# One pool of seven PSUM banks, and a short path for the first group's q

## What was changed

The three-bank ring and the two pairs become one tensor of seven banks. The planner picks a bank, or two neighbouring ones for "max", "qab" and "o_sel" jobs, by when each is free in its model, and TensorE waits for the job that held the bank before. Batch 0 (the diff's words call it batch 1) gets a new projection "q0ab" of the first group's 32 columns alone, as four row blocks of 256 tokens, with tables, selectors and split steps of its own on VectorE and ScalarE. Batch 0's k_split goes from GpSimd to VectorE and ScalarE, and its full q_split from VectorE to GpSimd (ScalarE keeps steps 1 and 3). The constants come in more and smaller loads, and the planner's parameters and order constraints are set anew.

```diff
-S_RING = 3
-SIDE_PAIRS = 2
+BANKS = 7
...
-DVE_JOBS = ("max", "qab", "kv", "f", "o_sel")
+DVE_JOBS = ("max", "qab", "kv", "q0ab", "f", "o_sel")
...
-    return [("kv", b), ("qab", b, 0), ("qab", b, 1)]
+    return [("kv", b)] + [("q0ab", b)] * (b == 0) + [("qab", b, 0), ("qab", b, 1)]
...
     if kind == "q_sel":
-        return [("q_split", b, r, 4) for r in range(2)]
+        return [("q0_split", b, 4)]
+    if kind == "q0_split":
+        return [("q0_split", b, e[2] - 1) if e[2] else ("q0ab", b)]
...
-    return {("qab", 0, 1): [("q_split", 0, 0, 0)], ("kT", 0, 0): [("q_split", 0, 1, 1)],
-            ("kT", 0, 1): [("q_split", 0, 0, 3)], ("q_split", 0, 0, 2): [("q_split", 0, 1, 0)],
-            ("q_sel", 0, 1, 0): [("max", 0, 0, 5)], ("x_stats", 1, 1): [("max", 0) + divmod(STATS1_AFTER, len(MAX_JOBS))],
+    first_max = lambda i: ("max", 0) + divmod(i, len(MAX_JOBS))
+    return {("qab", 0, 0): [("k_split", 0, 4), ("q0_split", 0, 4)], ("kT", 0, 1): [("q_sel", 0, 0, 1)],
+            ("q_sel", 0, 1, 0): [first_max(5)],
+            ("x_stats", 1, 0): [first_max(STATS0_AFTER)], ("x_stats", 1, 1): [first_max(STATS1_AFTER)],
...
+def banks_of(e):
+
+    if e[0] in ("max", "qab", "o_sel"):
+        return 2
+    return int(e[0] in ACT_JOBS or e[0] in DVE_JOBS)
...
+    def banks_ready(self, n):
+
+        if n == 1:
+            return min(self.bank_free)
+        return min(max(pair) for pair in zip(self.bank_free, self.bank_free[1:]))
+
+    def take_banks(self, n, t):
+
+        free = self.bank_free
+        if n == 2:
+            i = min(range(BANKS - 1), key=lambda i: (max(free[i], free[i + 1]), i))
+            return i, i + 1
+        t = max(t, min(free))
+        return max((i for i in range(BANKS) if free[i] <= t),
+                   key=lambda i: (min(free[max(i - 1, 0):i] + free[i + 1:i + 2]), i)),
...
-            cost[n] = c + WAIT * wait + SWITCH_COST * change
+            cost[n] = c + WAIT * wait + SWITCH_COST * change + CHANGE_COST.get((self.mode, shape_of(e)), 0)
...
-DVE_LEAD, ACT_LEAD, PV_LEAD, PV_SETS, SMALL_LEAD, LATE_LEAD = 1200, 1500, -500, 100, 0, 1000
+DVE_LEAD, ACT_LEAD, PV_LEAD, PV_SETS, SMALL_LEAD, LATE_LEAD = 2000, 1500, 500, 100, 500, 1000
...
-AHEAD = {"act": 500, "dve": 0, "pool": 500, "sp": 200}
+AHEAD = {"act": 0, "dve": 0, "pool": 500, "sp": 1000}
...
-SWITCH, SWITCH_COST = 105, 1
-NEAR, FEED, PV_RANK, SMALL_RANK = 100, 500, 0, 350
-X_GATE, X1_AFTER, STATS1_AFTER = -2, 16, 23
+SWITCH, SWITCH_COST = 105, 3
+NEAR, FEED, PV_RANK, SMALL_RANK = 250, 500, 0, 350
+STATS0_AFTER = 16
+X_GATE, X1_AFTER, STATS1_AFTER = -1.5, 16, 27
...
+CHANGE_COST = {(64, 128): -500, (128, 128): -200, (32, 32): 500}
...
-        score_ps = pb("score_ps", [P, S_RING, HALF])
-        side_ps = pb("side_ps", [P, SIDE_PAIRS, 2, HALF])
+        ps_banks = pb("ps_banks", [P, BANKS, HALF])
...
-            return score_ps[:, plan.n["slot", e] % S_RING, 0:n]
+
+            return ps_banks[:, plan.banks[e][0], 0:n]
...
+            def banks_free(e):
+
+                for old in plan.held[e]:
+                    if old[0] in ACT_JOBS:
+                        pe.wait_ge(slot_done, upto("slot", old))
+                    else:
+                        pe.wait_ge(pair_done, upto("pair", old))
...
-                    for n in range(3):
-                        for r in range(2):
-                            pe.wait_ge(q_split_steps[r], 5 * b + (2, 4, 5)[n])
-                        last = nc.tensor.matmul(ps, sel[rows, T_Q + n * P:T_Q + (n + 1) * P],
-                                                q_parts[rows, n, i * HALF:(i + 1) * HALF], start=n == 0, stop=n == 2)
+                    for r in range(2):
+                        for n in range(3):
+                            col = ((2 * i + r) * 3 + n) * P
+                            last = nc.tensor.matmul(by_tile(ps)[:, r::2, :], q0_pick[rows, col:col + P],
+                                                    by_tile(q0_parts[rows, n, :]), start=n == 0, stop=n == 2)
                     last.then_inc(slot_ready, 1)
+                elif kind == "q0ab":
+                    ps = take_pair(e)[:, 0, :]
+                    for n in range(2):
+                        for j in range(4):
+                            last = nc.tensor.matmul(ps[32 * j:32 * j + 32, n * QUARTER:(n + 1) * QUARTER],
+                                                    w[:, W_Q0 + 32 * n:W_Q0 + 32 * (n + 1)],
+                                                    xnT[:, j * QUARTER:(j + 1) * QUARTER], start=True, stop=True)
+                    last.then_inc(pair_ready, 1)
...
+                elif kind == "q0ab":
+                    dve.wait_ge(q0_tables_loaded, 16)
+                    dve.wait_ge(pair_ready, upto("pair", e))
+                    for n, (dst, table) in enumerate(((q0_a, q0_cos), (q0_b, q0_sin))):
+                        last = nc.vector.tensor_tensor(dst, pair_of(e)[:, 0, n * QUARTER:(n + 1) * QUARTER], table, ALU.mult)
+                    last.then_inc(pair_done, 1)
...
-                elif kind == "q_split" and e[1] > 0 and e[3] in (0, 2, 4):
+                elif kind == "q_split" and e[3] in (0, 2, 4):
                     _, b, r, i = e
                     if i == 0:
                         pool.wait_ge(pair_done, upto("pair", ("qab", b, r)))
```

More of the change, by code:

```diff
@@ L41 @@
 W_O, W_R, W_K, W_VF, W_MU = 296, 424, 552, 680, 808
-W_COLS = 810
-C_ID, C_EPS, C_COS, C_SIN, C_KCOS, C_KSIN = 0, 128, 129, 641, 1153, 1281
+W_Q0 = 810
+W_COLS = 874
+C_ID, C_EPS, C_KCOS, C_KSIN, C_COS, C_SIN = 0, 128, 129, 257, 385, 897
 C_PICK = 1409
 C_COLS = 1473
-T_ID, T_ROW, T_MASK, T_Q = 0, 128, 256, 320
-T_COLS = 704
+T_ID, T_ROW, T_MASK = 0, 128, 256
+T_COLS = 320
+QUARTER = S // 4
+PICKS = 12 * P
 BLOCKS = ((0, 4), (4, 8), (4, 6), (6, 8))
@@ L214, in streams @@
         "k": [("k_split", b, i) for i in range(5)] + [("kT", b, h) for h in range(2)],
+        "q0": [("q0_split", b, i) for i in range(5)] * (b == 0),
         "q sel": [("q_sel", b, h, i) for h in range(2) for i in range(2)] * (b == 0),
@@ L305, in needs @@
         "x_load": lambda: [("x_norm", b - 1, e[2])],
-        "x_stats": lambda: [("x_load",) + own] + [("q_split", 0, r, 4) for r in range(2)] * (b == 1),
+        "x_stats": lambda: [("x_load",) + own],
         "x_rstd": lambda: [("x_stats",) + own],
@@ L310, in needs @@
         "kv": lambda: both + [("k_split", b - 1, 4), last_pv(b - 2, 3, 1)],
+        "q0ab": lambda: both,
         "qab": lambda: both + [("q_split", b - 1, e[2], 4)],
@@ L369, in steps @@
     if kind == "k_split":
-        return [("pool", ((750, 900, 680, 880, 750) if b == 0 else (400, 550, 430, 550, 560))[e[2]], 80)]
+        if b == 0:
+            return [("act", 480, 180) if e[2] in (1, 3) else ("dve", 240, 150)]
+        return [("pool", (400, 550, 430, 550, 560)[e[2]], 80)]
+    if kind == "q0_split":
+        return [("act", 350, 180) if e[2] in (1, 3) else ("dve", 350, 150)]
     if kind in BULK:
@@ L378, in steps @@
     if kind == "q_sel":
-        return [("pe", 660 if e[2] + e[3] else 300, 200), EVICT]
+        return [("pe", 660, 200), EVICT]
     if e == ("x_load", 0, 0) or e == ("x_load", 0, 1):
@@ L386, in steps @@
             return [("act", 520, 180)]
-        return [("dve", (620, 0, 850, 0, 850)[e[-1]], 150)] if b == 0 else [("pool", 1220, 80)]
+        return [("pool", 1220, 80)]
     share = 1.0
@@ L416 @@
     "kv": [("pe", 1800, 250), ("dve", 600, 150)], "kT": [("pe", 400, 200), EVICT], "qab": [("pe", 1800, 250), ("dve", 1200, 150)],
+    "q0ab": [("pe", 800, 250), ("dve", 800, 150)],
     "prepare": [("pool", 200, 200)],
@@ L437, in __init__ @@
         self.done = {}
-        self.pair_free = [0.0] * SIDE_PAIRS
-        self.slot_free = [0.0] * S_RING
-        self.pairs = self.slots = 0
+        self.bank_free = [0.0] * BANKS
+        self.banks = {}
         self.units = self.sets = self.n_warm = 0
@@ L465, in ready @@
             t = max(t, self.done[norm])
[L466 to L469, removed]
+        n = banks_of(e)
+        if n:
+            t = max(t, self.banks_ready(n))
+            if e[0] == "unit" and UNITS[e[3]][2] == 0:
+                t = max(t, sorted(self.bank_free)[1] - EARLY)
         if e[0] == "unit":
-            if UNITS[e[3]][2] == 0:
-                t = max(t, self.slot_free[(self.slots + 1) % S_RING] - EARLY)
             if first_of_set(e[3]) and self.sets >= P_RING:
@@ L486, in take @@
         t = self.ready(e)
+        n = banks_of(e)
+        if n:
+            self.banks[e] = self.take_banks(n, t)
         for engine, time, tail in steps(e):
@@ L501, in take @@
             t = start + time + tail
[L502 to L507, removed]
+            if engine == ("dve" if e[0] in DVE_JOBS else "act"):
+                for bank in self.banks.get(e, ()):
+                    self.bank_free[bank] = t
             if e[0] in ("o_copy", "o_part") and engine == "act":
@@ L570, in warm @@
```

(133 more changed lines are left out.)

4 lines of the change are left out of this document (3 added, 1 removed).

## The computation

```python
# x: (4, 1024, 128); H = 16 heads, HD = 8; k and v have one head, shared by all
xn = layernorm(x)
q = rope((xn @ wq.T).reshape(b, s, H, HD).transpose(0, 2, 1, 3))
k, v = rope(xn @ wk), xn @ wv
scores = einsum('bhqd,bkd->bhqk', q, k) / sqrt(HD)      # causal: -inf above the diagonal
att = einsum('bhqk,bkd->bhqd', softmax(scores), v)
x = x + layernorm(att.transpose(0, 2, 1, 3).reshape(b, s, D) @ wo.T)
xn = layernorm(x)
xr, xk = (mu * xn + (1 - mu) * shifted(xn) for mu in (mu_r, mu_k))
x = x + layernorm(sigmoid(xr @ W_r.T) * (relu(xk @ W_k.T)**2 @ W_v.T))
```

## The kernel as it stood

| what | value |
|---|---|
| median of 3 runs | 504.46 us (501.4 to 504.47) |
| the profiled execution | 504.72 us, its span 503.0 us |
| PE busy | 482.3 us, 96% |
| DVE busy | 414.1 us, 82% |
| ACT busy | 397.5 us, 79% |
| POOL busy | 289.1 us, 57% |
| dummy products into out_ps | 228, 31.5 us busy |
| dummy products into score_ps | 82, 13.1 us busy |

### One profiled run, no edit

One profiled execution on the slowest core, in us unless ns is written; L12 is line 12 of the kernel. 1 busy time (PEld: TensorE's weight loads), 2 busy tenths in 40 slices (PEclk: granted clock), 3 DMA queues, 4 the chain that ended last, 5 costly groups with the idle time before them and its releaser, 6 DMA issues.

```text
span 503.0 us, 13778 instructions
## 1 busy us (share of the span) xinstructions
PE 482.3 (96%) x5276; PEld 217.8 (43%) x5276; DVE 414.1 (82%) x752; ACT 397.5 (79%) x858; POOL 289.1 (57%) x465
## 2 busy tenths in 40 slices
PE   8999999999999999999999999999999999999985
PEld 6554533344334543443445443354443434343454
DVE  3799788899898988889898989889889989815475
ACT  2323478868898799899898888898899898989943
POOL 1206444364417799698547899839248882596030
PEclk9999799999999999999999999999999999999999
DMA  5180100065200001445010002454100020001000
GB/s 191 38 185 12 45 3 14 12 169 114 48 15 13 13 12 46 104 121 127 15 34 14 12 6 56 107 117 82 41 8 23 14 66 7 7 13 54 1 21 23
DMA packets 23217, 25.17 MB, mean 50 GB/s; under 512 B 3952, under 2 KB 16496, under 8 KB 23152
## 3 DMA queue, kind: packets, MB, share of 16 engines
q1 hardware_dynamic: 19456, 22.46, 18.6%
q10 hardware_dynamic: 3696, 1.84, 1.2%
HBM read 11.44 MB, written 8.39 MB: 39 GB/s over the span
## 4 chain that ended last, share of the span: by engine, by line
PE 77%; DVE 10%; ACT 8%; issue 3%; DMA 1%; ACTq 0%; POOL 0%; DVEq 0%
PE out_ps L1137 28%; PE score_ps L1116 17%; PE side_ps L1158 12%; ACT probs L1290 6%; DVE neg_part L1442 4%; PE side_ps L1231 3%; PE score_ps L1256 3%; PE out_ps L1189 3%; DVE neg_max L1442 2%; PE score_ps L1269 2%; PE side_ps L1198 2%; PE side_ps L1163 2%; PE side_ps L1256 1%; ACT o_out L1297 1%; PE score_ps L1170 1%
## 5 line engine op out<-in xcount | busy, mean ns | idle before, releaser
L1290 ACT ACTIVATE probs<-score_ps 128x512 f32<-128x512 f32 (+2 forms) x640 | 314.5, 559 | 50.0 <-PE score_ps L1116 44.3
L1442 DVE TENSOR_REDUCE neg_part<-side_ps 128x2 f32<-128x1024 f32 (+7 forms) x256 | 240.6, 985 | 26.7 <-PE side_ps L1158 24.7
L1137 PE MATMUL out_ps<-probs,v 128*32 128x256 f32 (+1 forms) x2560 | 181.9, 369 | 4.3 <-ACT o_out L1297 3.3
L1116 PE MATMUL score_ps<-qs,k 51*128 51x512 bf16 (+2 forms) x640 | 140.9, 364 | 2.9 <-ACT probs L1290 2.0
L1158 PE MATMUL side_ps<-k,qs 48*128 48x512 bf16 (+7 forms) x768 | 131.1, 320 | 2.0 <-DVE neg_part L1442 1.0
L1545 POOL TENSOR_SCALAR_AFFINE_SELECT probs<-probs 128x512 f32<-128x512 f32 x128 | 80.6, 639 | 88.2 <-ACT probs L1290 84.7
L1442 DVE TENSOR_REDUCE neg_max<-side_ps 128x2 f32<-128x128 f32 (+7 forms) x128 | 91.7, 753 | 10.5 <-PE side_ps L1163 9.4
L1116 PEld LDWEIGHTS score_ps<-qs,k 51*128 51x128 bf16 x640 | 43.6, 93 | 103.5 <-ACT probs L1290 70.2
L1137 PEld LDWEIGHTS out_ps<-probs,v 128*32 128x32 f32 x2560 | 54.9, 108 | 62.9 <-issue 40.1
L1158 PEld LDWEIGHTS side_ps<-k,qs 48*128 48x128 bf16 x768 | 38.7, 94 | 51.5 <-DVE neg_part L1442 20.1
L1163 PE MATMUL side_ps<-sel 64*128 64x64 bf16 x512 | 56.5, 190 | 0.0
(11 more groups left out here) (112 smaller groups left out, 474.1 us busy)
## 6 DMA issues: line engine op xcount, KB each, us to landing
qs<-q_rows_dram SPq DMA_DIRECT2D x16, 288.0 KB, 4.6
att<-o_out SPq DMA_DIRECT2D x124, 32.0 KB
q_rows_dram<-q_parts SPq DMA_DIRECT2D x8, 384.0 KB, 3.6
q_rows_dram<-q_parts SPq DMA_DIRECT2D x8, 256.0 KB, 4.3
xres<-x SPq DMA_DIRECT2D x4, 512.0 KB, 4.1
xin<-x ACTq DMA_DIRECT2D x7, 256.0 KB, 4.1
out<-xn SPq DMA_DIRECT2D x7, 256.0 KB, 2.3
qs<-q_rows_dram SPq DMA_DIRECT2D x12, 96.0 KB, 2.1
```

The lines of the kernel that those rows point to most:

```text
L1116: nc.tensor.matmul(take_slot(e, n * width), k[rows, b % 2, kt * P:(kt + 1) * P], queries(b, rows, g, q, r, n, width), start=True, stop=True)\
L1137: last = nc.tensor.matmul(out_ps[32 * j:32 * j + VW, at + c0:at + c1], v[:, b % 2, kt, :], probs[:, set_of(end) % P_RING, n * width + c0:n ...
L1290: nc.scalar.activation(probs[:, set_of(e) % P_RING, at:at + n * width], slot_of(e, n * width), ACT.Exp, scale=SCALE).then_inc(slot_done, 1)
L1442: nc.vector.tensor_reduce(out=dst.rearrange("p (a t) -> p a t", a=2)[:, :, t % 8], in_=pair_of(e)[:, :, 0:k1 - k0], axis=mybir.AxisListTyp ...
```

## Measured

Faster: a run takes 1.6% less time than it did.

The kernel went from 503.63 us (median of four runs, 501.4 to 504.47; one of them was taken beside the changed kernel) to 495.77 us (median of four, 493.57 to 495.89): ratio 0.9842, 95% interval 0.9809 to 0.9874.

A forecast was written before the change was run, and what follows sets the result against it. The prediction took TensorE as the bound in the long middle, busy 427.74 of 440.00 us, so an earlier start reaches the end. Sum: 504.5 - 4.5 (opening) - 4 (shared banks) = 496 us, range 488 to 504.

The forecast's parts named there:

- The opening: Run's start, up to the first row-maximum product: first maximum starts near 18.7 us instead of 23.16 us, 4.5 us gained.
- The middle: Long middle, where TensorE is the bound: seven banks given out one by one recover 4 us of dummies and idle time.
- some 21 us of dummies and idle time on TensorE: Long middle: 8.6 us of dummies and 12.3 us idle on TensorE, of which the shared banks should recover part.
- both rings seldom stood full: PSUM banks in the middle: given, with unchanged products, as reason for taking only 4 us.
- the 8.6 us of dummies: TensorE in the long middle: dummy products said to run while a bank was awaited, 8.6 us.
- The late q of the other groups: Batch 1's full q, split on GpSimd at 1157 ns a step: later groups' q some 6 us later, counted as nothing.
- The strongest way to the other side: TensorE waits where evictions run later than modelled: 10 ns for some 900 jobs, 9 us; 505 or 509 us; over 1% slower 0.09.

## Afterwards

### Why the total was right, and what its parts were worth

**The main cause.** The gain comes from the shared pool of seven banks together with planner parameters that suit it. Without the new opening they took the kernel to 497.17 us beside 504.93 us (ratio 0.9837, 0.9802 to 0.9871), while the whole change stands at 0.9842 (0.9809 to 0.9874). What the pool does is seen in the products of the unit jobs on TensorE. Neighbouring unit jobs take their operands from partitions 0 to 50 and 64 to 114, and the traces show many such pairs started at once. Of the 640 products, 210 started within 0.05 us of the one before them in the kernel before, and 251 in the changed kernel. With the changed kernel's very order of jobs, but banks handed out by rings, it was 214, and the kernel took 526.11 us; there the rule for the banks is the only difference. The same products keep TensorE busy for 140.9 us before, for 141.2 us in that order with rings, and for 126.2 us with the pool:

```profile
L1116 PE MATMUL score_ps<-qs,k 51*128 51x512 bf16 (+2 forms) x640 | 140.9, 364 | 2.9 <-ACT probs L1290 2.0
L1195 PE MATMUL ps_banks<-qs,k 51*128 51x512 bf16 (+2 forms) x640 | 141.2, 364 | 8.2 <-ACT probs L1377 4.4
L1185 PE MATMUL ps_banks<-qs,k 51*128 51x512 bf16 (+2 forms) x640 | 126.2, 361 | 0.4
```

What kept pairs apart shows at the weight loads of these products (PEld), which come just before them: the idle time there that ended with one of ScalarE's exponentials, the reads that free a unit's bank, was 70.2 us before and 28.1 us after.

```profile
L1116 PEld LDWEIGHTS score_ps<-qs,k 51*128 51x128 bf16 x640 | 43.6, 93 | 103.5 <-ACT probs L1290 70.2
L1185 PEld LDWEIGHTS ps_banks<-qs,k 51*128 51x128 bf16 x640 | 39.1, 94 | 71.6 <-ACT probs L1367 28.1
```

How much of these 15 us reaches the end is not shown, and the pool alone is not enough: with it, the opening of before and the change's exact parameters 246 products started so and took 128.3 us, and yet that kernel took 518.35 us. On VectorE the work on the row maxima is the same, but its idle time in front of them falls from 37.2 us to 31.2 us, and the stretch from the first product for a maximum to the last join of maxima from 418.4 us to 411.3 us. The Trainium skill, Perfetto Trace Analysis, section Optimization Strategy, says that a gap that keeps coming back on the engine that should be saturated can mean that there is not enough PSUM for the next tile. This case agrees in part: VectorE's repeated waits for the products of the maxima shrank (24.7 us in 55 waits and 9.4 us in 28 before), though the number of banks stayed the same and only the rule by which they are handed out changed; but TensorE, the busiest engine, stood idle for only 2.0 us ahead of the products for the maxima before.

**The opening, sized at 4.5 us.** As a size of the start it was right: the first product for a maximum moved from 23.16 us to 18.80 us, where 18.7 us was forecast; 0.3 us of that is the first load of x, which landed earlier in this execution (4.16 us, 4.46 us before). As a term of the sum it was too large. With the new opening alone (rings and parameters of before) the kernel took 500.83 us beside 503.26 us, 2.6 us by the ratio (1.2 to 3.9). On top of the pool nothing is left that these runs resolve: 0.9842 against 0.9837, with either interval about 1.7 us wide to each side, and two planner parameters that differ. Yet 40 dummy products of 4.37 us in front of the first selection cost the changed kernel 3.1 to 3.9 us. So most of a start that moves under a fixed order does reach the end. That a plan made for the later start wins back what it lacks (408.1 us between first maximum and last join, 411.3 us in the changed kernel) is the likely reading, not a shown one; but the sum of two gains, each made with its own plan, does not hold.

**The middle, sized at 4 us.** The forecast was that the pool would recover part of some 21 us of dummies and idle time on TensorE, "since both rings seldom stood full and the products themselves stay the same". The size came near: the pool brought 5.1 us on top of the new opening alone (500.83 us to 495.77 us), 7.8 us without it, and 4.4 us in the account of the changed kernel's trace (7.1 us between first maximum and last join, less 2.7 us behind it, 61.4 us before and 64.1 us after; without the new opening 10.3 us less 3.9 us). The way there was another. Between first maximum and last join TensorE's idle time rose from 7.8 to 10.8 us and the dummies fell from 19.3 to 15.3 us, together 27.1 us before and 26.1 us after. The busy time of all other products fell from 391.3 to 385.2 us, in part because some slid behind the last join: the products stayed the same in number, but not in the time that they take up. Nor were the 8.6 us of dummies in the ring's banks "run while a bank was awaited": the planner puts them there only when the ring's next bank is free by its model. That both rings seldom stood full is what the waits before say:

```profile
L1158 PE MATMUL side_ps<-k,qs 48*128 48x512 bf16 (+7 forms) x768 | 131.1, 320 | 2.0 <-DVE neg_part L1442 1.0
```

But a plan laid around the rings does not run into them, so these 2.0 us say nothing of the orders that rings forbid. With the changed order and banks handed out by rings, TensorE's waits on the evictions of maxima rose from 3.6 us to 10.9 us and those ahead of the units on ScalarE's exponentials from nothing that shows to 4.4 us. Read from the changed kernel's trace alone, both terms look right (4.4 and 4.4 us); run one at a time they are not (2.6 us for the opening, 5.1 to 7.8 us for the pool). An opening that counted too much and a pool that counted too little made up for each other; that the total came out within 0.3 us of the forecast is luck.

**The late q of the other groups, counted as nothing.** In the changed kernel no wait on those loads shows in the trace, and the second group's maxima begin at 40.05 us while the first group's still run (joined at 41.5 us). With the new opening alone it was not free: there the chain of waits runs through GpSimd's split of q (18.12 to 25.07 us), the stores on SyncE's queue and the load of the first maxima behind them, and the first join came only 2.8 us earlier (43.1 us, 45.9 us before) although the first product came 4.4 us earlier.

**The strongest way to the other side** (banks given out by modelled times that the chip does not keep, 505 to 509 us) hardly came about with the parameters of the change: TensorE waited 3.6 us on the evictions of maxima, 1.5 us before. Its price of 10 ns for each of 900 jobs stood on no row, and the maxima (384) and exponentials (640) alone are 1024 jobs. It is not far from where the danger lies, though: the pool and the new opening with the parameters of before took 579.2 us, and the pool without the new opening under the change's exact parameters 518.35 us, against 497.17 us with two parameters set anew.

**Open.** Rings ran only with the parameters of before and with the changed kernel's order. Whether rings with some other parameters could gain as well, and whether the changed kernel gains by the two parameters set anew, was not run on the chip.

### What to carry to other kernels

When one engine's products feed several evicting engines, a common pool of buffers, handed out by a plan, can be worth more than separate rings of the same total size. A wait table of the tuned kernel cannot show it, since its order already avoids the waits; count instead how often jobs that could run side by side do so. Judge such a pool together with the order: the new order without the pool was 23 us slower than the kernel before, and the pool under parameters made for another plan 13 and 76 us. And do not add the gains of two parts that are both planned anew; run one part alone.

### What the runs showed of the hardware

TensorE's granted clock fell to half (0.50, so 1.2 of 2.4 GHz) for some microseconds, and at other times in one trace than in another. In the changed kernel an early fall comes after TensorE stood almost still for a microsecond, waiting for VectorE, which took statistics before it evicted the next maximum (busy us of PE, PEld, DVE, ACT, POOL, then the granted clock, DMA share, GB/s):

```profile
43.00:44.00 1.00, 0.77 (x8) 0.21 (x5) 0.97 (x8) 0.27 (x1) 0.92 (x2) 1.00 0.19 39
44.00:45.00 1.00, 0.02 (x2) 0.03 (x4) 1.00 (x6) 0.00 (x0) 0.84 (x3) 1.00 0.21 47
45.00:46.00 1.00, 1.00 (x8) 0.53 (x8) 1.00 (x2) 0.00 (x0) 1.00 (x2) 0.68 0.11 25
46.00:47.00 1.00, 1.00 (x5) 0.23 (x4) 1.00 (x2) 0.00 (x0) 0.92 (x2) 0.50 0.03 6
47.00:48.00 1.00, 1.00 (x5) 0.46 (x3) 1.00 (x2) 0.00 (x0) 1.00 (x2) 0.50 0.54 137
...
49.00:50.00 1.00, 1.00 (x9) 0.58 (x7) 0.24 (x2) 0.45 (x1) 1.00 (x2) 1.00 0.21 60
```

In the profiled execution of before it stood at half from 58 to 64 us; with the new opening alone, at the same parameters, it was full from 20 to 60 us. From the first join to the second these two took 28.0 us and 24.9 us. Up to 3 us of the difference of two single traces can thus come from the clock (an estimate from these two, whose plans are not quite the same there). Executions with the same mean clock tell the size of the opening better: at 0.994 the kernel before had spans of 501.0 to 501.6 us (six executions) and the kernel with the new opening alone 498.7 to 499.1 us (three), about 2.5 us less. That agrees with the 2.6 us by the ratio, and not with the 4.1 us between the two traces, which had 0.991 and 0.995.
